# A graph network's first stage: another order and form of its first loads, a two-row pass that spreads the source row, and nine warming passes in two parts

## The edit

The source list had come as a block already spread over 128 partitions, with the index columns behind it (130 KB, first on SyncE's queue). Now it comes as one row (first on ScalarE's queue); VectorE writes it as bf16 beside the row of edge numbers, and a matmul with two rows of weights (256 and 1) spreads the keys into PSUM, where VectorE reads them. The index columns travel with the small constants, second on ScalarE's queue. SyncE's first load is the first half of the transposed input with the query weight in one block. The adjacency load now stands behind the second half of the input. The warming passes are five ahead of the key pass and four behind it.

```diff
-WARM_UP = 12
+WARM_UP = (5, 4)
...
-        idx_i = sb("idx_i", [P, E + 2 * EC], I32)
-        wq = sb("wq", [P, P])
+        row_i = sb("row_i", [1, E], I32)
+        key_parts = sb("key_parts", [2, E], BF16)
+        key_scale = sb("key_scale", [2, P], BF16)
...
-        cst = sb("cst", [P, 6])
+        cst = sb("cst", [P, 6 + 2 * EC])
+        idx_i = cst[:, 6:6 + 2 * EC].bitcast(I32)
...
-            sp.dma_start(idx_i[:], idx).then_inc(S["s_idx"], 16)
-            for g in range(G):
-                sp.dma_start(xT[:, g * GRP:(g + 1) * GRP, :], xt[g]).then_inc(s_xt[g], 16)
-                if g == 0:
-                    sp.dma_start(we[:, 0:P], early[:, 0:P]).then_inc(S["s_adj"], 16)
+            sp.dma_start(xT0[:], first).then_inc(s_xt[0], 16)
+            sp.dma_start(xT1[:], xt1).then_inc(s_xt[1], 16)
+            sp.dma_start(we[:, 0:P], early[:, 0:P]).then_inc(S["s_adj"], 16)
...
-            pool.wait_ge(S["s_idx"], 16)
-            done(nc.gpsimd.tensor_copy(idx_pool[:].rearrange("p k c -> p (k c)"), idx_i[:, E:E + 2 * EC]))
+            pool.wait_ge(S["s_const"], 16)
+            done(nc.gpsimd.tensor_copy(idx_pool[:].rearrange("p k c -> p (k c)"), idx_i))
...
-            keep_warm(WARM_UP, bank(1, 3))
+            keep_warm(WARM_UP[0], bank(1, 3))
+            pe.wait_ge(S["key_ok"], 1)
+            mm(ps[:, 6, 0:E], key_scale[:], key_parts[:], start=True, stop=True).then_inc(S["key_mm"], 1)
+            keep_warm(WARM_UP[1], bank(1, 3))
...
-            pe.wait_ge(S["s_wq"], 16)
             queries(0)
...
-            act.dma_start(wq[:], w_q).then_inc(S["s_wq"], 16)
+            act.dma_start(row_i[:], src_row).then_inc(S["s_row"], 16)
             act.dma_start(cst[:], const).then_inc(S["s_const"], 16)
...
-            dve.wait_ge(S["s_idx"], 16)
+            done(v.memset(key_scale[:], 1.0))
+            v.memset(key_scale[0:1, :], float(E))
             dve.wait_ge(S["iota_ok"], 1)
-            v.tensor_copy(idx_col[:].rearrange("p k c -> p (k c)"), idx_i[:, E:E + 2 * EC])
-            done(v.scalar_tensor_tensor(out=key_row[:], in0=idx_i[:, 0:E], scalar=float(E), in1=e_row[:],
-                                        op0=ALU.mult, op1=ALU.add))
+            done(v.tensor_copy(key_parts[:], e_row[0:2, :]))
+            dve.wait_ge(S["s_row"], 16)
+            v.tensor_copy(key_parts[0:1, :], row_i[:]).then_inc(S["key_ok"], 1)
+            dve.wait_ge(S["s_const"], 16)
+            done(v.tensor_copy(idx_col[:].rearrange("p k c -> p (k c)"), idx_i))
...
+            dve.wait_ge(S["key_mm"], 1)
             for c in range(EC):
-                done(v.tensor_scalar(perm[:, c, :], key_row[:], key_col[:, c:c + 1], None, ALU.is_lt, ALU.add,
+                done(v.tensor_scalar(perm[:, c, :], ps[:, 6, 0:E], key_col[:, c:c + 1], None, ALU.is_lt, ALU.add,
                                      accum_out=rank[:, c:c + 1]))
```

More of the change, by code:

```diff
@@ L42, with build @@
 THIRD_PITCH = 132
-def build(nc, B, E, HEADS, SKIPS, xt, xn, idx, w_q, early, late, lstm_w, lbias, row_bias, const, out):
+def build(nc, B, E, HEADS, SKIPS, first, xt1, xn, src_row, early, late, lstm_w, lbias, row_bias, const, out):
     G = B // GRP
@@ L76, in sb_early @@
             return sb(name, shape, dt)
-        xT = sb_early("xT", [P, B, P])
+        xT0 = sb_early("xT0", [P, GRP + 1, P])
+        xT1 = sb_early("xT1", [P, GRP, P])
+        wq = xT0[:, GRP, :]
         x0 = sb("x0", [P, B, P])
         x0_hi, x0_lo = sb("x0_hi", [P, B, P], F32R), sb("x0_lo", [P, B, P], F32R)
-        idx_i = sb("idx_i", [P, E + 2 * EC], I32)
-        wq = sb("wq", [P, P])
+        row_i = sb("row_i", [1, E], I32)
+        key_parts = sb("key_parts", [2, E], BF16)
+        key_scale = sb("key_scale", [2, P], BF16)
         we = sb("we", [P, 4 * P])
@@ L106, in build @@
         e_col = sb("e_col", [P, EC])
-        key_row = sb("key_row", [P, E])
         key_col = sb("key_col", [P, EC])
@@ L186, in build @@
         x1_shift = sb("x1_shift", [P, GRP])
-        names = ("warm_ok s_idx s_wq s_adj s_early s_late s_x0 s_rows s_const s_lb swide_ok rbhi_ok u_ok x2w_ok "
+        names = ("warm_ok s_row key_ok key_mm s_adj s_early s_late s_x0 s_rows s_const s_lb swide_ok rbhi_ok u_ok x2w_ok "
                  "ident_ok ones_ok iota_ok mask_ok heads_ok own_dve own_pool var_ok powered_ok x1s_ok x1shift_ok rstd_ok perm_ok onehot_ok "
@@ L198, in build @@
         s_xt = [sem(f"s_xt{g}") for g in range(G)]
+        x_of = (xT0, xT1)
         s_lw = [sem(f"s_lw{k}") for k in range(SKIPS)]
@@ L472, in queries @@
                 for b in range(GRP):
-                    m = mm(tile(bank(g, 0), b), xT[:, g * GRP + b, :], wq[:], start=True, stop=True)
+                    m = mm(tile(bank(g, 0), b), x_of[g][:, b, :], wq, start=True, stop=True)
                 m.then_inc(S["q_mm"], 1)
-            pe.wait_ge(S["s_wq"], 16)
             queries(0)
@@ L501, in values @@
                 for b in range(GRP):
-                    m = mm(tile(bank(g, 1), b), xT[:, g * GRP + b, :], wval, start=True, stop=True)
+                    m = mm(tile(bank(g, 1), b), x_of[g][:, b, :], wval, start=True, stop=True)
                 m.then_inc(S["v_mm"], 1)
@@ L1085, in _ @@
             m.then_inc(S["swide_ok"], 1)
-            dve.wait_ge(S["s_const"], 16)
             dve.wait_ge(S["heads_ok"], 2)
@@ L1412, in _, with constants @@
                 normalise_tile(3, 1, b, tiles(r4[:, 1, :]), o_s[:, 1, :]).then_inc(S["out_ok"], 1)
-def constants(a, b1):
-    c = np.zeros((P, 6), np.float32)
+def constants(a, b1, ends):
+    c = np.zeros((P, 6 + ends.shape[1]), np.float32)
     c[[0, 1], 0] = 1.0
@@ L1423, in constants @@
     c[:, 5] = b1
+    c[:, 6:] = ends.view(np.float32)
     return c
@@ L1455 @@
     shared = {
-        "idx": cat(wide(src), src.reshape(-1, P).T, dst.reshape(-1, P).T),
-        "w_q": np.ascontiguousarray(np.asarray(L0_gnn_W_lin).T),
+        "src_row": np.ascontiguousarray(src.reshape(1, E)),
         "early": cat(adj, np.asarray(L0_gnn_W_val).T, np.asarray(adj).T, np.asarray(L0_gnn_W_out).T),
@@ L1464 @@
         "row_bias": np.ascontiguousarray(np.stack([wide(L1_gnn_bg0), wide(L1_gnn_bg1), wide(L2_gnn_b2)], axis=1)),
-        "const": constants(np.asarray(L0_gnn_a).reshape(P), np.asarray(L2_gnn_b1)),
+        "const": constants(np.asarray(L0_gnn_a).reshape(P), np.asarray(L2_gnn_b1),
+                           cat(src.reshape(-1, P).T, dst.reshape(-1, P).T)),
     }
@@ L1469 @@
         part = x[c * B:(c + 1) * B]
-        per_core.append({"xt": np.ascontiguousarray(part.reshape(B // GRP, GRP, P, P).transpose(0, 3, 1, 2)),
+        turned = part.transpose(2, 0, 1)
+        per_core.append({"first": cat(turned[:, 0:GRP], np.asarray(L0_gnn_W_lin).T[:, None, :]),
+                         "xt1": np.ascontiguousarray(turned[:, GRP:]),
                          "xn": np.ascontiguousarray(part.transpose(1, 0, 2)), **shared})
@@ L1474 @@
     args = [nc.dram_tensor(n, per_core[0][n].shape, mybir.dt.from_np(per_core[0][n].dtype), kind="ExternalInput").ap()
-            for n in ("xt", "xn", "idx", "w_q", "early", "late", "lstm_w", "lbias", "row_bias", "const")]
+            for n in ("first", "xt1", "xn", "src_row", "early", "late", "lstm_w", "lbias", "row_bias", "const")]
     out = nc.dram_tensor("out", (P, B, P), F32, kind="ExternalOutput").ap()
```

## What the kernel has to compute

```python
# x: (64, 128 nodes, 128), src and dst: (256,) int32
Xq = (H @ W_lin.T).reshape(bt, n, h, dh)
Xv = (H @ W_val.T).reshape(bt, n, h, dh)
Qs, Kt = Xq[:, src], Xq[:, dst]
e = jnp.einsum('behd,hd->beh', jax.nn.leaky_relu(Qs + Kt, 0.2), a)
e = e + jnp.log(A0[src, dst] + EPS)[None, :, None]
# softmax of e over the edges of one source, then a weighted sum of Xv[:, dst] by source
Y = jax.ops.segment_sum(attn[..., None] * Vt, src, num_segments=n)
x = layernorm(x + Y @ W_out.T)
```

## Where the time went without the edit

| | before |
|---|---|
| time, median of 3 runs | 113.18 us (112.93 to 113.25) |
| span of the profiled execution, slowest core | 111.5 us |
| spans of the 8 cores | 110.8 to 111.5 us |
| mean granted TensorE clock, by core | 0.981 to 0.991 |
| busy share of PE, DVE, ACT, POOL | 90%, 64%, 61%, 26% |
| share of PE in the chain that ended last | 61% |

### Its profile

The page is one execution under the profiler, slowest core; times in us unless marked ns, Lnnn a source line. Parts: engine busy times, 40 slices in busy tenths (PEclk is TensorE's granted clock), DMA queues, the critical chain, the costliest instruction groups (busy, mean ns, idle before and its releaser), DMA issues.

```text
span 111.5 us, 1907 instructions; the slowest of 8 cores (110.8 to 111.5 us)
## 1 busy us (share of the span) xinstructions
PE 100.7 (90%) x660; PEld 84.7 (76%) x660; DVE 71.5 (64%) x249; ACT 67.9 (61%) x192; POOL 28.5 (26%) x57
## 2 busy tenths in 40 slices
PE   6999999899999999899989998999979999999600
PEld 2389876699786448689979997999878989989500
DVE  0843986999663346165475756566884767978970
ACT  3027989334672399377669687786478172586750
POOL 6974402960000006500000000000264305050550
PEclk9999999999999999999999999999999999999995
DMA  3999993000000000000000000000000000000004
GB/s 77 159 244 309 312 313 128 3 3 0 0 0 6 3 0 0 0 0 0 0 0 6 0 0 0 0 0 6 0 3 0 0 0 0 6 3 0 0 23 165
DMA packets 2458, 4.93 MB, mean 44 GB/s; under 512 B 528, under 2 KB 1168, under 8 KB 2448
## 3 DMA queue, kind: packets, MB, share of 16 engines
q1 hardware_dynamic: 2160, 4.74, 14.7%
q10 hardware_dynamic: 288, 0.07, 0.3%
HBM read 4.28 MB, written 0.52 MB: 43 GB/s over the span
## 4 chain that ended last, share of the span: by engine, by line
PE 61%; DVE 17%; ACT 13%; POOL 3%; issue 3%; ACTq 0%; DVEq 0%
PE ps L669 21%; ACT gate_t L968 5%; PE ps L464 5%; PE ps L452 4%; DVE stats L1185 2%; PE ps L512 2%; ACT tanh_c L977 2%; PE ps L694 2%; PE ps L473 2%; PE ps L647 2%; PE ps L742 2%; PE ps L783 2%; PE ps L755 2%; PE ps L732 2%; PE ps L750 2%
## 5 line engine op out<-in xcount | busy, mean ns | idle before, releaser
L968 ACT ACTIVATE gate_t<-ps,gate_bias 128x128 f32<-128x128 f32 (+3 forms) x72 | 25.3, 422 | 6.9 <-PE ps L669 6.5
L669 PE MATMUL ps<-hid,lw 128*128 128x128 f32 (+2 forms) x96 | 15.2, 307 | 0.5 <-DVE hid L1261 0.4
L669 PEld LDWEIGHTS ps<-hid,lw 128*128 128x128 f32 x96 | 13.4, 191 | 1.5 <-DVE hid L1261 1.1
L669 PE MATMUL ps<-h_all,lw 128*128 128x256 f32 (+1 forms) x40 | 12.0, 448 | 0.0
L977 ACT ACTIVATE tanh_c<-gate_t 128x128 f32<-128x128 f32 (+2 forms) x18 | 6.2, 344 | 7.1 <-DVE gate_t L1251 6.2
L669 PEld LDWEIGHTS ps<-h_all,lw 128*128 128x128 f32 x40 | 7.5, 189 | 3.8 <-issue 2.6
L414 POOL TENSOR_TENSOR rstd<-var_eps,mhalf 128x4 f32<-128x4 f32 x1 | 1.0, 1043 | 34.1 <-DVE var_eps L1292 34.1
L669 PE MATMUL ps<-h_quads,lw 128*128 128x128 f32 x60 | 7.9, 278 | 0.5 <-DVE h_quads L1261 0.5
L936 ACT ACTIVATE log_var<-moments,ln_eps 128x2 f32<-128x2 f32 x14 | 4.1, 294 | 6.8 <-DVE moments L1191 6.8
L669 PEld LDWEIGHTS ps<-h_quads,lw 128*128 128x128 f32 x60 | 7.2, 192 | 0.9 <-DVE h_quads L1261 0.9
L669 PE MATMUL ps<-h_thirds,lw 128*128 128x168 f32 x44 | 7.2, 311 | 0.3 <-DVE h_thirds L1261 0.3
(11 more groups left out here) (220 smaller groups left out, 247.3 us busy)
## 6 DMA issues: line engine op xcount, KB each, us to landing
lw<-lstm_w SPq DMA_DIRECT2D x3, 512.0 KB, 10.7
wl<-late SPq DMA_DIRECT2D x1, 704.0 KB, 9.6
xT<-xt SPq DMA_DIRECT2D x2, 256.0 KB, 4.4
x<-xn SPq DMA_DIRECT2D x1, 512.0 KB, 8.0
out<-o_s SPq DMA_DIRECT2D x2, 256.0 KB, 2.2
lw<-lstm_w SPq DMA_DIRECT2D x1, 256.0 KB, 8.1
we<-early SPq DMA_DIRECT2D x1, 192.0 KB, 5.5
rb<-row_bias SPq DMA_DIRECT2D x1, 192.0 KB, 6.3
```

Of the source, the lines that this page charges most:

```text
L669: m = mm(gate_at(k, g, q), lw[:, mat, q, :], h, start=opens and opens_bank(k, q), stop=True, skip_group_check=True)
L968: m = activation(gate_out(k, g, q), gate_at(k, g, q), ACT.Tanh, scale=0.5 if p == 1 else 0.25, bias=gate_bias[:, p - 1, q:q + 1])
```

## On the chip

Change in run time: +2.5%.

| | before | after |
|---|---|---|
| time, median | 113.22 us (112.93 to 113.41) | 116.09 us (115.91 to 116.43) |
| ratio of the times | | 1.025 (95% interval 1.022 to 1.028) |
| span of the profiled execution, slowest core | 111.5 us | 114.3 us (its time: 116.11 us) |
| spans of its 8 cores | 110.8 to 111.5 us | 114.1, 114.3, 111.7, 114.3, 114.2, 111.9, 112.1, 112.6 us |
| mean granted clock, by core | 0.981 to 0.991 | 0.970 to 0.974 on the four long ones, 0.980 to 0.986 on the others |

A forecast was written before the change was run, and what follows sets the result against it. TensorE's own queue was taken to bound the start; queries would end 1.1 us earlier, but one-hots ending near 6.85 us would release the sort, gaining 0.7 us. Likeliest: 0.65 us off, 112.5 us, range 111.9 to 113.4 us.

The forecast's parts named there:

- TensorE's own queue bounds the start: Before the sort: twelve warming passes until 6.42 us, group 0 queries until 7.57 us, then the first sorting product at once.
- what the first sorting product gains or loses reaches the end: Front up to the logits: one chain, so what the first sorting product gains should reach the end.
- Three passes fewer bring the queries' end near 6.5 us: TensorE's start: 1.3 us of passes removed, key pass at most 0.2 us added, queries ending about 1.1 us earlier.
- the input half is there in time: Input load: landed 3.2 us after issue behind 130 KB now gone, so should be there when nine passes end.
- The price put on the key pass: TensorE's warming stretch: the added key pass was to take at most 0.2 us.
- The constants land at about 3.7 us: Load GpSimd's one-hots wait for: 3.7 us behind a 1 KB row, against 4.6 us; one-hots ending near 6.85 us.
- gain 0.7 us: Sort start: released by the one-hots near 6.85 us instead of 7.57 us, 0.7 us gained.
- That the one-hots and not VectorE's permutation release it: Sort start: both wait for the same load, but VectorE's work is shorter and doesn't bind.
- Half rate through part of the sort: TensorE in the sort: gaps opened by late one-hots keep it at half its rate; with the late start, 113.8 us.
- the way to the other side: Constants at 4.6 us, sort 0.15 us later, partly half rate: 113.8 us; chance of slower by over 0.3% 0.14.

## Looking back

### Why the prediction was wrong

The measured outcome is 2.9 us slower. It has two main causes of about the same size. First, with nine warming passes instead of twelve and the gaps that opened around and behind them, some of the eight cores ran the sort and what follows at half clock (1.2 GHz in place of 2.4 GHz), and the metric takes the slowest core: with twelve passes put back alone, the ratio to the kernel before fell from 1.025 to 1.014, 1.2 us, and with seven passes put into the gap behind the queries alone it fell to 1.017. Second, the index columns landed later, so the one-hots and with them the sort did: with the constants also moved to the head of SyncE's queue, the ratio fell on to 1.0038, another 1.2 us. The split depends on the order and is good to about half a microsecond: with the constants moved alone the ratio fell to 1.012, 1.5 us, and the twelve passes then brought 0.9 us. What remains, 0.4 us, fits the key pass, which took 0.32 us in TensorE's chain; no run took that pass out, so this part is read from a trace and not isolated.

Step by step:

- *TensorE's own queue bounds the start, and what the first sorting product gains or loses reaches the end.* The second half is right: the delay was 2.78 us at the queries of group 1 and 2.8 us at the end of the span. The first half holds for the core that was read, whose one-hots had 1.2 us of room. It doesn't hold for all: on core 6 of the same trace of the old kernel they ended at 7.1 us, and TensorE waited 0.68 us for them.
- *Three passes fewer bring the queries' end near 6.5 us, and the input half is there in time.* Right: 6.3 us on the slowest core, 6.3 to 6.9 us on all. The price put on the key pass, at most 0.2 us, was too low: 0.32 us.
- *The constants land at about 3.7 us instead of 4.6 us, since a 1 KB row stands ahead of them and no longer 64 KB.* This step failed. They landed at 4.7 to 5.7 us. I had interpolated between two landings, and had read the old one on one core, where it took 3.4 us; the other cores showed up to 5.0 us in the same trace. The weight ahead was not the main thing that held them: the median over the cores, from issue to landing, was 4.3 us behind it and 4.0 us behind the 1 KB row. Issued first on ScalarE's queue the constants still took 3.3 to 3.8 us, and ahead of the input half on SyncE's queue 1.6 to 2.2 us. In the Trainium skill, DMA: Bandwidth & Descriptors, Queues, rings and completion order, each DMA engine serves the queues in turn and finishes a packet before it switches; the landings here fit that, but no run here shows the packets themselves. So the sort did not gain 0.7 us: it lost 1.0 us on the slowest core, 8.59 us against 7.57 us. That the one-hots and not VectorE's permutation release it was right: the permutation was done at 7.7 us on that core, the one-hots at 8.5 us.
- *Half rate through part of the sort only if the constants still land at 4.6 us, the whole worth 113.8 us.* This step failed too, in its size and its condition. It was named as the way to the other side, at a loss of 0.6 us in all. The load came later than the 4.6 us of that case, and half clock cost 1.7 us between two cores: two cores of one execution that started the sort at the same 8.59 us, one at a granted clock of 0.50 and one at 1.00, ended at 114.3 and 112.6 us. The three passes removed were counted as 1.3 us of idle work; they also kept TensorE busy until its inputs came. And half rate needed no late constants: with these moved to the head of SyncE's queue, two cores waited 0.46 and 0.76 us for the input half behind the nine passes, needed 2.1 us for eight queries instead of 1.05 us, and spanned 113.2 and 113.0 us where the other six had 110.3 to 111.3 us. In one execution of the old kernel with nine passes one core did the same (0.70 us of waiting, 2.04 us for the queries, a span of 112.6 us against 110.2 to 110.5 us).
- *One core stands for all.* Not written, but assumed. Where half clock strikes one core or more of eight, it is the time: an execution of the changed kernel with seven cores at 111.8 to 112.8 us and one at 114.1 us took 115.91 us.

The Trainium skill, TensorE: Matmul & The Clock Gate, What's actually happening, says of this clock that "the default state is throttled, and activity releases the throttle". The traces agree: in the changed kernel the first warming passes start 0.43 us apart, 512 columns at the 1.2 GHz level, and the later matmuls of a core that keeps its clock run at twice that rate (four sorting matmuls of 256 columns in 0.44 us).

Open: what length of gap, after how much work, brings the clock down. With twelve passes a core idled 2.16 us before the sort and kept its full rate; with nine, the four cores that idled 1.9 to 2.3 us lost it (one of them only after its first four sorting matmuls) and the four that idled 1.0 to 1.7 us did not. Open too is why the constants land late beside the large load; no run changed the large load itself.

### What to carry to other kernels

Before a warming pass is taken out, ask what TensorE will wait for next, on the core where that load comes last, not on the one that the page shows; a pass that covers a wait is not spare. Before a small load is put beside a large one on another queue, look at how long such a pair takes to land: if several engines hang on the small one, try it ahead of the large one on the same queue, and see what waits for the large one then. And read a landing time on all cores: here it varied by 1.8 us among them in a single execution.

### What the runs showed of the hardware

- A load of 5 KB over 128 partitions needed 3.3 to 4.3 us from issue to landing beside a 320 KB load on the other queue, and 1.6 to 2.2 us ahead of it on the same one. That isn't free for the large load: issued 0.4 us later, it took 3.1 to 5.1 us instead of 2.7 to 3.9 us, and on four of eight cores the wait for it opened a gap behind nine passes.
- Half rate came in two forms. After an idle stretch of 1.9 to 2.3 us the granted clock fell on four cores of the changed kernel, and the record shows 0.50. Where the rate had not yet risen, as on the core that needed 2.04 us for eight queries, the record shows 1.00 all the while; there only the matmuls' own spacing tells it.
- What a gap behind the warming passes did went with whether the rate had risen before it: in the old kernel with nine passes, a core whose passes took 3.42 us waited 1.14 us and then did eight queries in 1.13 us; one whose passes took 4.02 us, half rate throughout, waited 0.70 us and then needed 2.04 us. Read the duration of the passes ahead of a gap.
- A gap in the middle of the warming passes works like fewer passes: with the constants ahead of the row on ScalarE's queue and so 0.8 to 1.3 us of waiting ahead of the key pass, all eight cores did their eight queries in 1.60 us or more instead of 1.05 us.
